# One attention layer's causal-mask products merged into one per head and issued ahead of the scores

**Trace summary.** The page is one execution under the profiler, slowest core; times in us unless marked ns, Lnnn a source line. Parts: engine busy times, 40 slices in busy tenths (PEclk is TensorE's granted clock), DMA queues, the critical chain, the costliest instruction groups (busy, mean ns, idle before and its releaser), DMA issues.

```text
span 153.4 us, 1974 instructions; the slowest of 8 cores (148.4 to 153.4 us)
## 1 busy us (share of the span) xinstructions
PE 139.3 (91%) x696; PEld 92.4 (60%) x696; DVE 76.9 (50%) x193; ACT 54.1 (35%) x120; POOL 56.8 (37%) x66
## 2 busy tenths in 40 slices
PE   3799969999999999875999999999985999999992
PEld 1365646764666555423666774546432889999882
DVE  6883694333313012475438694350126279676562
ACT  3033212231232421102211434455420585777730
POOL 5845960111071750059999940000004100014330
PEclk9999855555555555899555555555579689999999
DMA  3779423000000012000400000000000000000001
GB/s 60 174 201 297 171 103 137 0 0 2 0 2 0 0 33 108 0 0 0 139 0 0 4 0 0 0 0 0 0 4 0 0 0 0 6 0 0 0 0 34
DMA packets 3049, 5.66 MB, mean 37 GB/s; under 512 B 592, under 2 KB 1888, under 8 KB 3040
## 3 DMA queue, kind: packets, MB, share of 16 engines
q1 hardware_dynamic: 2896, 5.48, 11.8%
q10 hardware_dynamic: 144, 0.07, 0.2%
HBM read 5.41 MB, written 0.13 MB: 36 GB/s over the span
## 4 chain that ended last, share of the span: by engine, by line
PE 47%; issue 20%; POOL 16%; DVE 10%; ACT 3%; DMA 2%; POOLq 1%; SPq 0%; DVEq 0%; ACTq 0%
POOL W_low L304 8%; PE bank L982 7%; POOL W_high L301 6%; PE bank L1025 6%; PE bank L836 4%; PE bank L869 4%; PE bank L834 3%; PE bank L760 3%; PE bank L904 3%; DMA cols<-in_cols 2%; PE bank L837 2%; PE bank L835 2%; DVE shift_cols L611 1%; POOL rstd L296 1%; PE bank L872 1%
## 5 line engine op out<-in xcount | busy, mean ns | idle before, releaser
L596 DVE TENSOR_REDUCE neg_max<-bank 128x3 f32<-128x384 f32 (+1 forms) x32 | 19.7, 624 | 30.9 <-PE bank L837 19.1
L760 PE MATMUL bank<-mask_qk,ident_bf 128*128 128x512 bf16 (+3 forms) x70 | 24.6, 434 | 2.5 <-POOL mask_kq L290 2.5
L422 ACT ACTIVATE probs<-bank 128x384 f32<-128x384 f32 (+1 forms) x32 | 16.9, 543 | 28.1 <-PE bank L870 15.8
L304 POOL TENSOR_TENSOR W_low<-W,W_high 128x1024 fp32r<-128x1024 f32 x8 | 18.8, 2351 | 0.6
L296 POOL TENSOR_TENSOR rstd<-var_eps,minus_half 128x2 f32<-128x2 f32 x4 | 2.8, 708 | 39.1 <-DVE var_eps L517 39.1
L301 POOL TENSOR_TENSOR W_high<-W,one 128x1024 fp32r<-128x1024 f32 x8 | 15.1, 1893 | 3.7 <-DMA W<-in_experts 3.7
L476 ACT ACTIVATE probs<-bank,cols 128x256 f32<-128x256 f32 x32 | 13.3, 465 | 5.4 <-PE bank L982 5.4
L760 PEld LDWEIGHTS bank<-mask_qk,ident_bf 128*128 128x128 bf16 x70 | 7.8, 113 | 12.2 <-issue 5.8
L703 DVE TENSOR_TENSOR k_stack<-probs,q_stack 128x512 fp32r<-128x512 f32 x16 | 11.7, 737 | 5.5 <-ACT q_stack L483 5.3
L334 POOL TENSOR_SCALAR_AFFINE_SELECT probs<-probs 128x256 f32<-128x256 f32 x12 | 4.6, 407 | 23.2 <-ACT probs L422 23.2
L617 DVE RECIPROCAL y_inv<-bank 128x8 f32<-128x8 f32 x8 | 1.6, 205 | 21.3 <-PE bank L917 21.3
(11 more groups left out here) (189 smaller groups left out, 294.9 us busy)
## 6 DMA issues: line engine op xcount, KB each, us to landing
W<-in_experts SPq DMA_DIRECT2D x8, 512.0 KB, 5.2
wmod<-in_L_wmod SPq DMA_DIRECT2D x1, 256.0 KB, 4.5
w_in<-in_w_in SPq DMA_DIRECT2D x1, 192.0 KB, 4.1
w_in<-in_L_ffn_w_qkv SPq DMA_DIRECT2D x1, 192.0 KB, 6.3
rows_bc<-in_rows SPq DMA_DIRECT2D x1, 132.0 KB, 5.2
x_in<-in_x SPq DMA_DIRECT2D x1, 128.0 KB, 2.5
wmod<-in_L_wmod SPq DMA_DIRECT2D x1, 128.0 KB, 3.4
w_out<-in_L_attn_Wo SPq DMA_DIRECT2D x1, 64.0 KB, 4.2
```

What stands on the lines that cost most here:

```text
L304: pool.tensor_tensor(W_parts[1][:, e, :], W[:, e % W_RING, :], W_parts[0][:, e, :], ALU.subtract).then_inc(w_low, 1)
L422: act.activation(p[:, 0:width], col_bank[n % 2][:, 0:width], ACT.Exp, scale=SCALE).then_inc(cols_free, 1)
L596: dve.tensor_reduce(neg_max[L][:, n // GH, 0:blocks, n % GH], src, AX.X, ALU.max, negate=True).then_inc(rows_free, 1)
L760: pe.matmul(ps[:, 0:P * m], ident_bf[:, :], mask_qk[:, None, :].to_broadcast([P, m, P]), start=True, stop=True)
```

**Starting point.**

| | before |
|---|---|
| median of 3 runs | 154.75 us (153.86 to 154.76) |
| profiled execution: span of the slowest core (core 4) | 153.4 us |
| spans of the 8 cores | 148.4 to 153.4 us |
| PE busy | 139.3 us (91%), 696 matmuls |
| DVE / ACT / POOL busy | 76.9 / 54.1 / 56.8 us |

**Task.**

```python
att = jnp.einsum('bhqd,bhkd->bhqk', q, k) * scale
mask = jnp.tril(jnp.ones((t, t), dtype=bool))[None, None]
att = jnp.where(mask, att, jnp.float32(-jnp.inf))
att = jax.nn.softmax(att, axis=-1)
y = jnp.einsum('bhqk,bhkd->bhqd', att, v)
...
x = x + ga * _L0_attn_ref(h, ...)          # layer 0, causal
h = _layernorm(x, axis=-1) * (1 + cb) + sb
x = x + gb * _L0_ffn_ref(h, ...)           # layer 1, full attention, then experts
```

**Change tried.** In layer 0, the two mask products of a head (each 128 columns) become one of 256 columns. It writes the first and third blocks of the bank through a strided view, it is issued ahead of the head's score products with `start=True`, and the scores accumulate onto it with `start=False`; the middle block has no mask, and its score product is its first write. The same is done in `scores_cols` for heads 12 to 15. Heads 0 to 11 of `scores_cols` and all of layer 1 issue what they did before, and the order of `scores_rows`, `shift_queries` and `scores_cols` in a step is unchanged.

```diff
+            def over_diagonals(ps):
+
+                return ps[:, 0:3 * P].rearrange("p (a k) -> p a k", a=3)[:, 0:3:2, :]
+
             def scores_rows(L, n):
...
                 if L == 0:
-                    pe.matmul(ps[:, 0:P], q[:, 0:P], k[:, 0:P], start=True, stop=True, tile_position=at)
-                    pe.matmul(ps[:, 0:P], ident_bf[:, :], mask_qk[:, :], start=False, stop=True, skip_group_check=True)
-                    pe.matmul(ps[:, P:3 * P], q[:, P:T], k[:, :], start=True, stop=True, tile_position=at)
-                    ins = pe.matmul(ps[:, 2 * P:3 * P], ident_bf[:, :], mask_qk[:, :], start=False, stop=True, skip_group_check=True)
+                    pe.matmul(over_diagonals(ps), ident_bf[:, :], mask_qk[:, None, :].to_broadcast([P, NT, P]), start=True, stop=True)
+                    pe.matmul(ps[:, 0:P], q[:, 0:P], k[:, 0:P], start=False, stop=True, tile_position=at, skip_group_check=True)
+                    ins = pe.matmul(ps[:, P:3 * P], q[:, P:T], k[:, :], start=False, stop=True, tile_position=at, skip_group_check=True)
...
-                if L == 0 and n < POOL_MASKED:
-                    pe.matmul(ps[:, 0:T], k[:, 0:P], q[:, :], start=True, stop=True, tile_position=at)
-                    ins = pe.matmul(ps[:, T:T + P], k[:, P:T], q[:, P:T], start=True, stop=True, tile_position=at)
-                elif L == 0:
-                    pe.matmul(ps[:, 0:T], k[:, 0:P], q[:, :], start=True, stop=True, tile_position=at)
-                    pe.matmul(ps[:, 0:P], ident_bf[:, :], mask_kq[:, :], start=False, stop=True, skip_group_check=True)
-                    pe.matmul(ps[:, T:T + P], k[:, P:T], q[:, P:T], start=True, stop=True, tile_position=at)
-                    ins = pe.matmul(ps[:, T:T + P], ident_bf[:, :], mask_kq[:, :], start=False, stop=True, skip_group_check=True)
+                if L == 0:
+                    by_pe = n >= POOL_MASKED
+                    if by_pe:
+                        pe.matmul(over_diagonals(ps), ident_bf[:, :], mask_kq[:, None, :].to_broadcast([P, NT, P]), start=True, stop=True)
+                    pe.matmul(ps[:, 0:T], k[:, 0:P], q[:, :], start=not by_pe, stop=True, tile_position=at, skip_group_check=by_pe)
+                    ins = pe.matmul(ps[:, T:T + P], k[:, P:T], q[:, P:T], start=not by_pe, stop=True, tile_position=at, skip_group_check=by_pe)
```

**Predicted.** TensorE was taken to bound layer 0's stretch; ten row heads and four late column heads saving 0.37 us each gave 14 x 0.37 = 5.2 us, so 154.75 - 5.2 = 149.5 us, range 147.2 to 152.4.

**After the run.** New time over old: 0.936, so faster.

The changed kernel takes 145.01 us (median of 5 runs, 144.45 to 146.04) against 154.76 us before (5 runs): a ratio of 0.936, with a 95% interval of 0.928 to 0.945. Every ratio here compares only those executions of the two kernels in which no die of the chip was slowed, so it need not equal the ratio of the two medians. The forecast was 149.5 us in a range of 147.2 to 152.4 us: the direction was right, the size was not.

The account below looks back on a forecast made before the run.

Parts of the forecast that it names:

- TensorE bounds the stretch, so what it sheds moves the end: Layer 0's attention, 28 to 40 us: TensorE busy 12.00 of 12.00 us, so whatever it sheds should move the layer's end.
- A score that accumulates onto a fresh mask may wait for it: Layer 0's scores: waiting for the mask's write eats the saving; with a longer low-clock stretch later, end near 157 us.
- A head's scores cost 0.97 us instead of 1.34 us: Masked heads' score products in layer 0: about 0.33 + 0.39 + 0.25 = 0.97 us a head, saving 0.37 us.
- The step that failed: Layer 0's total saving: ten row heads (6 to 15) and four late column heads, 14 x 0.37 = 5.2 us.
- The sum: Layer 0's heads behind the wait: 14 x 0.37 = 5.2 us, from 0.97 us a head instead of 1.34 us.
- 0.37 us a head: Row heads 6 to 15 and four late column heads: each saves 0.37 us by dropping one product.
- The row heads before the first shift pass gain nothing, as TensorE waits there for VectorE: Row heads 0 to 5, issued before the shift products at 21.90 us: no gain, TensorE waits for VectorE's maxima.

**Why the prediction had the direction right and the size wrong.**

In this part, row scores and column scores are a head's score products with queries and with keys on the partitions, a filler is a mask product whose result nobody reads, a step issues the row scores of one head and the column scores of an earlier one, and the stretch is layer 0's attention from the end of VectorE's first split of the row maxima to the activation that writes its result, yT.

The main cause of the measured 9.75 us: ahead of the scores, the mask product no longer parts the 32-row products from each other. Two things follow, TensorE turns less often between the full array and a tile, and row and column scores of different heads, in different quarters of the array, start at the same time and overlap. The merge of two products into one adds nothing to that: with two mask products of 128 columns, both ahead of the scores, the kernel took 144.69 us against 145.01 us with one merged product, and with one merged product behind the scores 148.45 us.

One step with a filler product, at a granted clock of 0.50, streams 1,152 columns (128 of filler, 256 of mask, 384 of row scores and 384 of column scores) in every kernel. What differs is how often a tile product follows a full-array product (an entry into a tile), and whether tiles overlap. The last column is the whole stretch on the core whose granted clock in it was lowest (0.50 to 0.52):

| the step's order | entries into a tile | overlap | step | stretch |
|---|---|---|---|---|
| before: filler, row, mask, row, mask, columns | 3 | no | 2.18 us | 40.3 us |
| one mask product behind the row scores | 2 | no | 1.88 us | 34.7 us |
| mask ahead, filler between rows and columns | 2 | no | 1.88 us | 34.9 us |
| mask ahead, rows and columns forced into one quarter | 1 | no | 1.48 us | 34.0 us |
| mask ahead, two products of 128 columns | 1 | yes | 1.16 us | 32.1 us |
| the change | 1 | yes | 1.16 us | 32.2 us |

Going from three entries to two took 0.30 us off the step, from two to one 0.40 us (0.13 us of it because the filler and the mask became neighbours), and the overlap 0.32 us.

The weight loads of the changed kernel's step (core 1, PEld) show what the overlap hides:

```profile
31.84 0.28 PEld L839 LDWEIGHTS bank<-k_stack,q_stack 32*128 32x128 f32 x1 [0.30 <-issue]
31.85 0.28 PEld L875 LDWEIGHTS bank<-q_shift,k_stack 32*128 32x128 f32 x1
```

The first load of a tile starts only with its product, 0.35 us after the mask product, and the two quarters load at the same time, here and again at 32.01 us. With all four products in one quarter the loads start one after another, at 32.00, 32.17, 32.38 and 32.60 us. The four products take 0.73 us (31.84 to 32.57) instead of 1.05 us (32.00 to 33.05). That does not show that the columns of two quarters stream at the same time: at the 0.21 us that 256 columns took at the shortest (32.60 to 32.81 us), 768 columns one behind the other would come to 0.63 us (an estimate), still less than 0.73 us. Whether the 0.32 us are hidden loads and waits or columns streamed side by side stays open.

Point by point:

- "TensorE bounds the stretch, so what it sheds moves the end" held. TensorE was idle for 0.39 us of the stretch before and after, 8.7 of the mean core's 10.1 us came out of it (8.1 us at the same clock), and the second layer and the experts behind it kept their mean lengths within 0.6 us. On the slowest cores themselves, core 4 before and core 1 after, the rest differs with the core's clock: 153.4 to 142.7 us is 8.1 us of the stretch, 2.6 us of the second layer (granted clock 0.61 there before, 0.72 after), 1.2 us of the end, and 1.2 us lost ahead of the stretch.
- "A score that accumulates onto a fresh mask may wait for it", the feared loss, did not show. A score product started 0.35 us behind its mask product of 256 columns (31.49 to 31.84 us), against the 0.33 us that a filler of that width cost before a product of another bank.
- "A head's scores cost 0.97 us instead of 1.34 us" was near in the cost and wrong in the saving where a head stands by itself. In the place where no column scores are its neighbours, the changed kernel has the mask at 36.69 us and the product behind the head's scores at 37.73 us, 1.04 us. The two score products had been priced at 0.39 and 0.25 us, in the order of a step where the wider one comes first; they took 0.27 and 0.45 us, as the wider one is last and a full-array product follows it. The same head took 1.18 us before (39.73 to 40.91 us), as the product behind it was a full-array product like its last mask, so here the change saved 0.14 us.

```profile
36.69 0.39 PE L838 MATMUL bank<-mask_qk,ident_bf 128*128 128x256 bf16 x1
37.01 0.47 PE L839 MATMUL bank<-k_stack,q_stack 32*128 32x128 f32 x1
37.28 0.52 PE L840 MATMUL bank<-k_stack,q_stack 32*128 32x256 f32 x1
37.73 0.58 PE L856 MATMUL bank<-q_stack,ident_r 128*128 128x256 f32 x1
```

- The step that failed is the next one: that row head's saving was taken as that of the whole step. The sum priced the products of one head and left the column scores beside them (0.39 + 0.23 us) and the filler (0.22 us) as they were: 0.97 + 0.62 + 0.22 = 1.81 us. Measured is 1.16 us. Almost all of the difference is three terms that the sum left out. The column scores overlapped with the row scores (0.32 us). Even without overlap they cost 0.45 instead of 0.62 us once they followed a tile product (32.60 to 33.05 us, with both in one quarter), 0.17 us. And the filler and the mask, now side by side, start 0.08 or 0.09 us apart, where filler and tile product had stood 0.22 us apart, 0.13 us. The trace of before showed the overlap already: a column product at 23.86 us and the next head's row product at 23.87 us, in a step without a filler between them.
- Where the miss lies can be read between the shift products, with which TensorE subtracts the row maxima from the queries, once for four heads (slowest cores, granted clock 0.50). They start at 21.90, 30.31, 41.27 and 49.16 us before and at 23.11, 30.35, 38.11 and 43.95 us after. The three parts between them shrank from 8.41, 10.96 and 7.89 us to 7.24, 7.76 and 5.84 us, by 1.17, 3.20 and 2.05 us for 4, 4 and 2 row heads. At 0.37 us a head, 1.48, 1.48 and 0.74 us had been expected. The first saving is smaller, since in two of its steps the column scores overlapped with the next row scores already, and the mask ahead of the row scores now parts those. In the second part three steps gained an overlap within themselves and took 1.02 to 1.03 us less each, and the fourth head 0.14 us less. The four late column heads and what follows them saved 13.0 - 11.3 = 1.7 us, near the 1.5 us of the sum.
- "The row heads before the first shift pass gain nothing, as TensorE waits there for VectorE" is neither confirmed nor refuted, and more than VectorE's own work sets when the wait ends. These heads took 0.89 us each (row scores at 15.18 and 16.07 us) and take 0.64 us (masks at 16.74 and 17.38 us), both at full clock. On the slowest cores TensorE then waited 2.71 us after the change against 1.37 us before. On all 8 cores of both kernels, VectorE's three small operations ahead of the shift products, of which one takes 0.17 us by itself, stretched to as much as 2.2 us, and the last one stretched ended 0.01 to 0.04 us after GpSimd had ended a pass over the expert weights. On the changed kernel's slowest core GpSimd's pass ends at 23.03 us and VectorE's operation at 23.06 us:

```profile
20.69 2.34 POOL L304 TENSOR_TENSOR W_low<-W,W_high 128x1024 fp32r<-128x1024 f32 x1
20.87 2.19 DVE L611 TENSOR_TENSOR shift_cols<-neg_max,shift_cols 128x8 fp32r<-128x8 f32 x1
```

So the stretch begins where a pass of GpSimd ends. That GpSimd's pass holds VectorE up is read from these times; no run moved the passes. The mean start became 0.8 us shorter, and single cores spread from 18.2 to 23.1 us there; how much of it is the change's is open. So are the 0.5 us of the second layer, whose granted clock differs from core to core (0.61 to 0.72).

Of the turns, the Trainium skill's page "TensorEngine Tiling (Array Packing)", section "Key Properties", says that changing the tiling mode drains TensorE. The trace agrees: a 256-column row product is followed by a product of the same tile after 0.32 us (32.28 to 32.60 us, rows and columns forced into one quarter) and by a full-array product after 0.45 us (37.28 to 37.73 us in the changed kernel). The same section says that different tiles can load weights and multiply in parallel. The trace agrees for the starts: weight loads and products of two quarters start at 31.84 and 31.85 us, and with both in one quarter they start one after another.

**What to carry to other kernels.**

When small products run in tiles of the array, price the order, not only the products: a full-array product (here a mask or a filler) that stands between two tile products costs the turns out of the tile and back, and, if the tiles lie in different quarters, their overlap as well. Here that was 0.72 us for one product of 128 columns. A product that already stands beside another full-array product gains little from being moved: that head saved 0.14 us. Collect the full-array products at one end of the step, and let products of different quarters and different PSUM banks be neighbours in program order. An additive mask is free to move ahead of the scores, as a sum does not care which part comes first; and merging two products of the same weights was worth nothing measurable here once they stood side by side. Before calling one engine the reason of a wait, look at what the others end at that moment.

**What the runs showed of the hardware that was not expected.**

- One full-array filler of 128 columns, moved in between two tile products without adding any work, lengthened the step from 1.16 to 1.88 us; the same filler next to the mask product moved the next start by 0.08 us.
- Two 32-row products in different quarters of the array start within 0.01 us of each other, and the queue order of four of them (two of rows, then two of columns) did not keep the third from starting 0.27 us ahead of the second (31.85 and 32.12 us). In the same quarter the third started 0.32 us behind the second.
- A full-array product of 128 columns behind another with the same weights costs 0.11 us at a granted clock of 0.50, half of the 0.21 us that 256 columns of a score product took at the shortest. Splitting the mask product in two cost nothing measurable (stretch 31.1 against 31.5 us).
- A VectorE operation on 128 x 8 elements took 0.17 us on some cores and 2.2 us on others, and in the second case it ended 0.02 to 0.04 us after a GpSimd operation that had run beside it.
